# Second mixture of experts: the first expert's rows are issued before its first weight chunk, and the next chunks wait for the rows

### What does this kernel compute?

```python
xg = xpad[buf]                                   # 8 x 512 tokens x 512
h = jax.nn.gelu(jnp.einsum('ecd,edh->ech', xg, W1) + b1[:, None, :], approximate=False)   # W1: 8 x 512 x 2048
out = jnp.einsum('ech,ehd->ecd', h, W2) + b2[:, None, :]                                  # W2: 8 x 2048 x 512
weighted = out * w[..., None]
final = jnp.zeros((N + 1, C), xf.dtype).at[buf.reshape(-1)].add(weighted.reshape(-1, C))
```

### What does the change do?

SyncE issues the first expert's rows before chunk 0, then waits until the rows have landed, and only then issues chunks 1 to 3. The rest of the program is the same.

```diff
                 def rows(e):
                     sp.dma_start(x[:], table[bass.ds(e * CAP, CAP), :].rearrange("(s p) d -> p s d", p=P)).then_inc(x_in, 16)
 
+                rows(0)
                 chunk(0, 0)
-                rows(0)
+                sp.wait_ge(x_in, 16)
                 for n in range(1, R):
                     chunk(0, n)
                 with sp.Fori(0, E - 1) as e:
```

### What does the profiler show before the change?

The page is one execution under the profiler, slowest core; times in us unless marked ns, Lnnn a source line. Parts: engine busy times, 40 slices in busy tenths (PEclk is TensorE's granted clock), DMA queues, the critical chain, the costliest instruction groups (busy, mean ns, idle before and its releaser), DMA issues. The chain is left out here.

```text
span 2151.9 us, 38717 instructions
## 1 busy us (share of the span) xinstructions
PE 1949.9 (91%) x15941; PEld 1711.0 (80%) x15941; DVE 1289.9 (60%) x1812; ACT 1147.8 (53%) x1249; POOL 427.8 (20%) x319
## 2 busy tenths in 40 slices
PE   5869999999978469999959999769999999999998
PEld 4859999999975259999947877558888888888886
DVE  7799988998756547777759334533434434343342
ACT  4699988887947445555524133143525435354351
POOL 2033221122122402222211401460101101011011
PEclk9979999999989779999979999879999999999999
DMA  6465655554113468888767412263525345253432
GB/s 255 159 207 203 198 185 160 163 185 51 58 52 94 138 225 254 253 247 250 210 197 268 142 49 85 76 162 120 142 91 139 96 132 142 82 139 106 132 103 98
DMA packets 166554, 325.30 MB, mean 151 GB/s; under 512 B 16107, under 2 KB 53099, under 8 KB 162272
## 3 DMA queue, kind: packets, MB, share of 16 engines
q1 hardware_dynamic: 148096, 287.56, 41.3%
q0 software_dynamic: 18336, 35.98, 8.2%
HBM read 227.23 MB, written 104.97 MB: 154 GB/s over the span
## 5 line engine op out<-in xcount | busy, mean ns | idle before, releaser
L2186 DVE TENSOR_TENSOR moe_w_lo<-moe_raw,moe_w_hi 128x2048 fp32r<-128x2048 f32 x64 | 146.8, 2294 | 233.6 <-ACT moe_w_hi L2143 233.6
L795 PE MATMUL attn_acc<-heads_vals,gat_adj 128*128 128x99 bf16 x2048 | 284.2, 209 | 0.0
L793 PE MATMUL attn_acc<-heads_vals,one_x 128*128 128x99 bf16 (+1 forms) x2048 | 239.6, 230 | 14.4 <-DVE one_x L707 9.1
L793 PE MATMUL attn_acc<-heads_vals,heads_mask 128*128 128x99 bf16 (+1 forms) x2048 | 237.3, 228 | 0.1
L2143 ACT CAST moe_w_hi<-moe_raw 128x2048 fp32r<-128x2048 f32 x64 | 122.2, 1909 | 206.8 <-PE moe_y_ps L2111 192.5
L660 ACT ACTIVATE heads_mask<-gat_s_row,heads_big_s 128x2048 fp8e4<-128x2048 f32 x104 | 197.8, 1988 | 29.5 <-PE attn_acc L795 29.5
L793 PEld LDWEIGHTS attn_acc<-heads_vals,one_x 128*128 128x128 fp8e4 x2048 | 197.5, 98 | 15.6 <-issue 15.2
L660 ACT ACTIVATE one_x<-gat_s_row,heads_big_s 128x2048 fp8e4<-128x2048 f32 x101 | 192.1, 1988 | 23.4 <-PE attn_acc L795 23.4
L795 PE MATMUL attn_acc<-heads_vals,attn_below 128*128 128x99 bf16 x2048 | 202.6, 210 | 1.7 <-issue 1.7
L173 PE MATMUL moe_h_ps<-moe_x_hi,moe_w_hi 128*128 128x512 f32 x512 | 200.3, 391 | 1.6 <-DVE moe_x_lo L2191 1.6
L174 PE MATMUL moe_h_ps<-moe_x_lo,moe_w_hi 128*128 128x512 f32 x512 | 200.1, 391 | 0.0
(11 more groups left out here) (360 smaller groups left out, 4766.2 us busy)
## 6 DMA issues: line engine op xcount, KB each, us to landing
moe_raw<-in_L_ffn_W_dram SPq DMA_DIRECT2D x64, 1024.0 KB, 5.1
sent<-all_zeros SPq DMA_DIRECT2D x10, 3084.0 KB
moe_wg<-in_L_ffn_w_gate_dram SPq DMA_DIRECT2D x23, 768.0 KB, 7.5
moe_wu<-in_L_ffn_w_up_dram SPq DMA_DIRECT2D x23, 768.0 KB, 9.2
moe_wd<-in_L_ffn_w_down_dram SPq DMA_DIRECT2D x23, 768.0 KB, 10.6
gat_s_row<-s_rows SPq DMA_DIRECT2D x16, 1024.0 KB, 6.4
diff_a<-in_adj_dram SPq DMA_DIRECT2D x32, 512.0 KB, 5.2
one_seq<-sent SPq DMA_DIRECT2D x23, 514.0 KB, 3.9
```

Of the source, the lines that this page charges most:

```text
L793: mm = pe.matmul(o[:, 0:first], mask[u][:, j, cols], both[:, 0:first], start=(j == 0 and b % 2 == 0), stop=(j == NT - 1), skip_group_check ...
L795: mm = pe.matmul(o[:, 3 * C1:6 * C1], second, both[:, 3 * C1:6 * C1], start=False, stop=(j == NT - 1), skip_group_check=True)
L2186: dve.tensor_tensor(w_lo[n % 2][:], raw[:, n % R], w_hi[n % 2][:], ALU.subtract).then_inc(w_low, 1)
```

### How long did it take before?

| what | value |
|---|---|
| time, median of 3 runs | 2152.33 us (2151.55 to 2156.27) |
| time of the profiled execution | 2153.7 us |
| its span | 2151.9 us |
| TensorE busy | 1949.9 us (91%) |
| VectorE busy | 1289.9 us (60%) |
| ScalarE busy | 1147.8 us (53%) |
| TensorE busy, 1437 to 1460 us of the span | 23.00 of 23.00 us |
| granted TensorE clock, 1417 to 1427 us | 0.50 of full speed |
| granted TensorE clock, 1437 to 1460 us | 1.00 of full speed |

### What happened to the run time?

The edit hardly moved the run time (+0.22%).

| kernel | median | ratio to before |
|---|---|---|
| before (20 runs) | 2155.32 us | |
| changed (20 runs) | 2159.95 us | 1.0022 (95% interval 1.0014 to 1.003) |

The account below looks back on a forecast made before the run. The transfer of the first expert's rows (11.70 us) was taken as the bound; most of its 4 us gain goes to chunk 0's cast and low part, leaving 1.6 us. Forecast 2151.0 us, 8 in 10 between 2148.0 and 2154.0.

Parts of the forecast that it names:

- both transfers in at 1412.5 us: Start of the stage: rows and chunk 0, 2.10 MB, estimated in at 1412.5 us, rows first, from summed DMA rates.
- the forecast gain of 1.6 us at the start: On VectorE, the rows' first low part was to start near 1416.7 against 1418.28 before, 1.6 us earlier.
- The series of 4.2 us behind chunk 0: On ScalarE and VectorE, chunk 0's cast and low part, 1.90 + 2.29 us, now on the path ahead of the rows.
- The strongest way to the other side: Rows slow by themselves, never under 8.0 us: chunk 0 lands near 1415, time 2153.5 us; slower by over 0.2% had 0.06.
- The late issue of chunks 1 to 3, seen as harmless: Chunk 1, issued some 5 us later, was expected to land by its cast, at 1421.85 before, or shortly after.
- The size of the effect, a microsecond or two: Whole kernel: an effect of a microsecond or two of 2152, under the bound of 4.3 us, reaching the end nearly whole.

### Why was the prediction wrong?

**What makes the kernel slower.** Of the two first transfers, the first expert's rows and weight chunk 0, the second lands late in either order: the rows 11.70 us after their issue before, chunk 0 11.45 us in the changed kernel. But more work stands behind it now. ScalarE and VectorE take chunk 0 ahead of the rows, so that its cast and low part (1.90 + 2.29 us) come in series behind the late landing, and the rows, in since 1413.5 us, wait for it. From the landing of the second transfer to the first product it took 6.17 us in the four traces with the old order, 8.45 us in the six with the new one, and 4.38 us where ScalarE and VectorE took the rows first. So the first product comes 20.77 us after the stage's first transfer instead of 18.74. With the rows split ahead of chunk 0 the changed kernel fell from 1.0022 of before to 0.9989 (0.9980 to 0.9998), though the chunk landed as late as ever.

The late landing itself is due to GpSimd's scatter of 4096 tags of 8 bytes, which runs on the DMA queues at the same time. With the scatter held until both transfers had landed, the second one landed 7.75 us after its issue in the changed order and 7.69 us in the old one; both kernels gained by it, to 1.0001 (0.9990 to 1.0012) and 0.9984 (0.9975 to 0.9993) of before, and the changed one stayed 4.4 us behind the other (2155.52 against 2151.11 us).

**The step that failed: both transfers in at 1412.5 us.** The prediction added up the DMA rates of the kernel before until they made the 2.10 MB of both transfers, and took that time for the landing of the second. It is 8.7 us after the stage's first transfer; chunk 0 landed 12.3 us after it (1419.85 - 1407.53). These 3.6 us turn the forecast gain of 1.6 us at the start into the loss of 2.0. A landing comes after the bytes. In the changed kernel the slices up to 8 us after the start add up to 2.07 MB (the bias rows and perhaps some of chunk 1 among them), 4.3 us ahead of the landing, and packets begun about then took up to 3.8 us. With the wait put in alone, every packet of data of the two transfers had ended at 8.2 us, and the rows landed at 10.9. The kernel before could have told: 1.88 MB had moved by 1411 us, and the rows still landed only at 1416.4. The prediction so set a landing of before that had the scatter's delay in it against one of the changed kernel without it.

With the tag scatter held, chunk 0 landed 8.6 us after the start and the first product came at 17.07 us; the prediction's sum gave 17.16 (1412.5 + 4.2 + 4.29 - 1403.83). So its sum fits a kernel without the scatter, which the prediction left out. That it fits to 0.1 us is partly luck: it took the rate of the trough, 161 GB/s, for the last bytes, and no time from the last packet to the landing.

**The series of 4.2 us behind chunk 0: right.** From the landing of chunk 0 (1419.85) to the first product (1428.30) it took 8.45 us, forecast 4.2 + 4.29. With the tags held in both kernels the changed order is 2.3 us behind the old one at the first product (17.07 against 14.73 us), which is what the two tails differ by (8.45 - 6.17).

**The strongest way to the other side: right in its effect, wrong in its reason.** The prediction's case for a loss was that the rows are slow by themselves, since none of their eight transfers took under 8.0 us, so that chunk 0 would come near 1415 and the time be 2153.5 us (by its own sum, 1415 + 4.2, the rows' first low part would start at 1419.2 and not at 1419.4). Chunk 0 did land late behind the rows, at 1416.2 if the stage had begun as before (12.3 us after its first transfer). But the rows are not slow by themselves: issued first they landed in 5.5 us.

**The late issue of chunks 1 to 3, seen as harmless: right in the traces, open in the time.** The cast of chunk 1 waited for it 0.17 us in one trace of the changed kernel and not at all in the other, and the wait without the swap was timed at 0.9997 of before (0.9988 to 1.0007).

**The size of the effect, a microsecond or two: right for the stage, but as a loss; too small for the time.** The prediction held that what the start gains or loses reaches the end nearly whole, since TensorE is busy behind it. The stage is 1.3 and 1.7 us longer in the two traces of the changed kernel. In the first of them the first product is 2.0 us late, and TensorE's granted clock, 0.82 instead of 0.74 in the 10 us from the first product on, gives 0.8 us of that back. The time is 4.6 us longer in one set of runs and 4.2 us in another. The swap without the wait gave 1.0003 and 1.0008, and with chunk 1 ahead of the wait 1.0008; so some 3 us more than the stage appear in the changed kernel, where chunk 1 waits for the rows. No trace shows where they are, and this stays open: the traces show the cause of less than half of the 4.6 us. The forecast of 2151.0 us was taken from 2152.33 us for before, the median of three runs; over twenty it is 2155.32, which is another 3 us of the miss and none of the prediction's reasoning.

The Trainium skill, "DMA: Bandwidth & Descriptors", section "Issuing engines are not separate DMA queues", says that transfers issued from the sync, scalar and gpsimd engines end up on the same 16 DMA engines and interleave there. The runs agree in so far as holding GpSimd's scatter alone took SyncE's second transfer from 11.45 to 7.75 us; which engine carried a packet the traces don't show. By what way so few bytes (32 KB in all) hold up the landing of large transfers for microseconds no run here shows.

### What carries over to other kernels?

When two transfers have to be in before work can start, and the engines take them in a fixed order, change the order of issue and that of the consumers together: behind the one that lands last should stand the shorter tail. Here the old order had the shorter tail (6.17 us against 8.45), and the new order became the better one only when ScalarE and VectorE took the rows first (4.38 us). Read a landing from what waits for it, not from the bytes that had moved by then, and look for every other queue that is busy in the same stretch, however few its bytes. A gain of like size lay in the scatter of small elements that could wait: holding it in the old order gave 0.9984 of before (0.9975 to 0.9993), against 0.9989 (0.9980 to 0.9998) for the new order with the rows taken first.

### What was not expected of the hardware?

A scatter of 4096 elements of 8 bytes, one indirect transfer of 128 about every 1.3 us, brings the rate of the large transfers beside it down. In the changed kernel it fell from some 390 GB/s to between 20 and 190 GB/s for 7.5 us, with DMA engines that show busy for most of it: the 2 KB packets took 314 ns in the mean instead of 101, and single ones 3.8 us. With the scatter held, the packets ahead of its first one, 13.8 us after the stage's start, took 91 ns. The rate began to fall one to three microseconds behind the first tag packets in both places of the scatter, though with the tags held fewer chunks were in flight by then.

The landing suffers even where the packets don't show it. With the wait put in alone, the last packet of data of the first two transfers had ended at 8.2 us, and the second of them was reported landed only at 10.9 us, while the engines showed idle; with the scatter held the second transfer was in at 8.6 us.

The stage's first transfer came between 1401.75 and 1412.33 us of the span in eleven traces, with the same program ahead of it. A difference of a few microseconds between two spans must be read stage by stage before any of it is explained.
